# A decoder of six stages: cross-attention scales outputs instead of probabilities and projects in float32r, and self-attention turns its first half sooner

### What does this kernel compute?

```python
xn, ln = layernorm(x), layernorm(latents)
q  = ln @ Wq                                     # 128 -> 1024
kv = concatenate([xn @ Wkv, ln @ Wkv], axis=1)   # 256 rows, 128 -> 2048
qn, kn = rmsnorm(q, qn_g) * scale, rmsnorm(k, kn_g)   # per head of 64
sim  = einsum('bhid,bhjd->bhij', qn, kn)         # masked for the context keys
attn = softmax(sim, axis=-1)
out  = einsum('bhij,bhjd->bhid', attn, v)
return out @ Wout + bout
```

### What does the change do?

In cross-attention the probabilities stay unscaled; the reciprocal sums (one operation per item instead of four) are cut by GpSimd into three bfloat16 parts, transposed and spread by TensorE over the channels with a constant matrix, and VectorE multiplies the unscaled outputs by them in PSUM. The ten projections of an item use three float32r products of split operands each instead of one float32 product; GpSimd splits the operand of each item and ScalarE and VectorE the weights once. The rows of the mask lie on 32 partitions and not on one. VectorE copies transposed q, k ahead of v and of the scaling of q, k, and two small operations of VectorE stand two slots sooner. q and k lie in a ring of eight buffers instead of twelve. In self-attention `turn(..., 0)` moves from the start of a step to the step before, ahead of the q, k, v products.

```diff
@@ self_attention, tensor
             def body(t, p):
-                if live(i4, NB):
-                    turn(i4, b4, 0)
                 if live(i3, NB):
                     scores(i3, b3, 1)
...
                     last.then_inc(pv_ps, 1)
+                if live(i3, NB):
+                    turn(i3, b3, 0)
                 i, b = t - 1, (t - 1) % 2
@@ cross_attention, gpsimd
+            def split(i, b):
+                wait(pool, rd_s, i + 1)
+                wait(pool, rd3_p, i - 1)
+                wait(pool, rd3_s, i)
+                left = rden[:, b]
+                for n in range(3):
+                    part = rd3[:, b, NH1 * n:NH1 * n + NH1]
+                    wait(pool, part_s, i * 4 + 2 * n)
+                    cut = nc.gpsimd.tensor_copy(part, left)
+                    if n == 2:
+                        cut.then_inc(rd3_s, 1)
+                        break
+                    cut.then_inc(part_s, 1)
+                    wait(pool, part_s, i * 4 + 2 * n + 1)
+                    nc.gpsimd.tensor_tensor(rest[:, n], left, part, ALU.subtract).then_inc(part_s, 1)
+                    left = rest[:, n]
...
+                    if c == 5 and live(t - 1, NB):
+                        i, b = t - 1, (t - 1) % 2
+                        wait(pool, nT_s, i + 1)
+                        wait(pool, v_p, (i - 3) * 4)
+                        nc.gpsimd.tensor_copy(nTp[0][:, i % 4], nT[:, b]).then_inc(nTh_s, 1)
+                        wait(pool, nTh_s, i + 1)
+                        nc.gpsimd.tensor_tensor(nTp[1][:, i % 4], nT[:, b], nTp[0][:, i % 4].bitcast(F32), ALU.subtract
+                                                ).then_inc(nTp_s, 1)
@@ cross_attention, vector
-            nc.vector.tensor_scalar(mrow[0:1], mask8[:], -1.0, 1e30, ALU.add, ALU.mult).then_inc(prep, 1)
+            nc.vector.tensor_scalar(mrow[0:NB], mask8[:], -1.0, 1e30, ALU.add, ALU.mult).then_inc(prep, 1)
...
+                    if s == 0 and live(i5, NB):
+                        wait(dve, ex, i5 * 8 + 8)
+                        wait(dve, rd3_s, i5 - 1)
+                        nc.vector.reciprocal(rden[:, (p - 5) % 2], den[:, (p - 5) % 2]).then_inc(rd_s, 1)
...
-                    if s % 2 and live(i4, NB):
-                        h0 = 2 * (s - 1)
-                        wait(dve, ex, i4 * 8 + (s + 1))
-                        nc.vector.reciprocal(rden[:, b4, h0:h0 + 4], den[:, b4, h0:h0 + 4]).then_inc(rd_s, 1)
-                        wait(dve, rd_s, i4 * 4 + (s + 1) // 2)
-                        for h in range(h0, h0 + 4):
-                            last = nc.vector.tensor_scalar(prob[:, b4, h], prob[:, b4, h], rden[:, b4, h:h + 1], None,
-                                                           ALU.mult)
-                        last.then_inc(pn_s, 1)
+                    i, b, g = (t - 6, p, 1) if s == 2 else (i5, (p - 5) % 2, 0)
+                    if s in (2, 5) and live(i, NB):
+                        wait(dve, spread_p, i * 2 + g + 1)
+                        wait(dve, o_s, i * 2 + g + 1)
+                        wait(dve, y_p, i - 1)
+                        nc.vector.tensor_tensor(oT[:, b, 4 * g:4 * g + 4], tq_b[:].rearrange("p (c s) -> p c s", c=4),
+                                                o[:, b, 4 * g:4 * g + 4], ALU.mult).then_inc(oT_s, 1)
...
+                    if s == 3 and live(i5, NB):
+                        wait(dve, rd3_p, i5 + 1)
+                        wait(dve, spread_p, (i5 - 1) * 2)
+                        nc.vector.tensor_copy(rd3T[:, (p - 5) % 2], rd_ps).then_inc(rd3T_s, 1)
@@ cross_attention, tensor
+            def product(dst, i, src, c0):
+                for k, (m, n) in enumerate(((0, 0), (0, 1), (1, 0))):
+                    last = nc.tensor.matmul(dst, nTp[m][:, i % 4, src], w_p[n][:, c0:c0 + 512],
+                                            start=(k == 0), stop=(k == 2))
+                return last
...
+            def spread(i, b, g, i3):
+                if g:
+                    wait(pe, tq_a, i3 * len(TQ_ACT) + 1 if live(i3, NB) else NB * len(TQ_ACT))
+                    wait(pe, oT_s, i * 2 + 1)
+                else:
+                    wait(pe, tq_d, i3 * len(TQ_DVE) + 2 if live(i3, NB) else NB * len(TQ_DVE))
+                    wait(pe, oT_s, i * 2)
+                    wait(pe, rd3T_s, i + 1)
+                for n in range(4):
+                    last = nc.tensor.matmul(tq_b[:, 128 * n:128 * n + 128], K.spread_of[:, 4 * g + n, :], rd3T[:, b],
+                                            start=True, stop=True)
+                last.then_inc(spread_p, 1)
...
-                        wait(pe, pn_s, i5 * 4 + (s // 2 + 1))
+                        wait(pe, ex, i5 * 8 + 2 * (s // 2) + 2)
...
+                    if s == 2 and live(i6, NB):
+                        spread(i6, b6, 1, i3)
+                    if s == 5 and live(i5, NB):
+                        spread(i5, b5, 0, i3)
...
-                        nc.tensor.matmul(proj[c % 2][:], nT[:, b2, src], w[:, c0:c0 + 512], start=True, stop=True
-                                         ).then_inc(qk_p, 1)
+                        src, c0 = QK[c]
+                        product(proj[c % 2][:], i2, src, c0).then_inc(qk_p, 1)
...
+                        if c == 2:
+                            wait(pe, oT_s, i6 * 2 + 2)
+                        if c == 4:
+                            wait(pe, oT_s, i5 * 2 + 1)
...
+                    if s == 2 and live(i5, NB):
+                        wait(pe, rd3_s, i5 + 1)
+                        wait(pe, rd3T_s, i5)
+                        wait(pe, nT_s, min(t, NB))
+                        wait(pe, r_s, t - 6)
+                        nc.tensor.transpose(rd_ps, rd3[:, b5], K.identb[:]).then_inc(rd3_p, 1)
```

More of the change, by code:

```diff
@@ L109, in load_later @@
                  A["L1_xattn_" + w].rearrange("(p o) -> p o", o=1))
-    load(K.wx1_in, K.wq1[:], A["L1_xattn_Wq"])
-    load(K.wx1_in, K.wkv1[:], A["L1_xattn_Wkv"])
+    load(K.wx1_in, K.w_raw[:, 0:INNER], A["L1_xattn_Wq"])
+    load(K.wx1_in, K.w_raw[:, INNER:3 * INNER], A["L1_xattn_Wkv"])
     load(K.wx1_in, K.wout[:], A["L1_xattn_Wout"].rearrange("(c p) d -> p c d", p=128))
+    load(K.wx1_in, K.spread_of[:].rearrange("p c m -> p (c m)").bitcast(F32), A["c_spread_of"])
     load(K.wx1_in, K.bout[:], A["L1_xattn_bout"].partition_broadcast(128))
@@ L139, in load_stage @@
     K.qg = sb("qg_scaled", [128, 1])
-    K.wq1 = sb("wq1", [D, INNER])
-    K.wkv1 = sb("wkv1", [D, 2 * INNER])
+    K.w_raw = sb("w_raw", [D, 3 * INNER])
+    K.spread_of = sb("spread_of", [128, INNER // 128, 128], BF16)
     K.wout = sb("wout", [128, INNER // 128, D])
@@ L1130, in cross_attention @@
     NC = 6
-    QK = [(1, K.wq1, 0), (1, K.wq1, 512), (1, K.wkv1, 0), (1, K.wkv1, 512), (0, K.wkv1, 0), (0, K.wkv1, 512)]
-    V = [(1, INNER), (1, INNER + 512), (0, INNER), (0, INNER + 512)]
+    KV = INNER
+    QK = [(1, 0), (1, 512), (1, KV), (1, KV + 512), (0, KV), (0, KV + 512)]
+    V = [(1, KV + INNER), (1, KV + INNER + 512), (0, KV + INNER), (0, KV + INNER + 512)]
     QK_AT = {0: 0, 1: 1, 3: 2, 4: 3, 6: 4, 7: 5}
@@ L1160, in cross_attention @@
         nT = sb("nT", [D, 2, 2, S])
-        nT2 = sb("nT2", [D, 2, 2, S])
-        sq = sb("sq", [S, 2, 512])
+        nTp = [sb(f"nT_part{n}", [D, 4, 2, S], F32R) for n in range(2)]
+        w_p = [sb(f"w_part{n}", [D, 3 * INNER], F32R) for n in range(2)]
+        oT = K.w_raw[:, 0:2 * INNER].rearrange("p (b c s) -> p b c s", b=2, c=C)
+        sq = K.w_raw[:, 2 * INNER:3 * INNER].rearrange("p (b n) -> p b n", b=2)
         ss = sb("ss", [S, NC, 8])
@@ L1165, in cross_attention @@
         rs = sb("rs", [S, NC, 8])
-        qk = sb("qk", [S, 2, NC, 512])
+        RING = 8
+        qk = sb("qk", [S, RING, 512])
         v = sb("v", [S, 2, 2, INNER])
@@ L1174, in cross_attention @@
         probT = sb("probT", [S, 4, 4, S])
-        oT = sb("oT", [128, 2, C, S])
+        rd3 = sb("rden3", [S, 2, 128], BF16)
+        rest = sb("rden_rest", [S, 2, NH1])
+        rd3T = sb("rden3T", [128, 2, S], BF16)
+        o = sb("o", [128, 2, C, S])
         r = sb("r", [S, 2, D])
-        mask8 = sb("mask8", [1, NB, S], mybir.dt.uint8)
-        mrow = sb("mask_row", [128, NB, S], BF16)
-        onesr = sb("ones_row", [128, S], BF16)
+        mask8 = sb("mask8", [NB, S], mybir.dt.uint8)
+        mrow = sb("mask_rows", [128, S], BF16)
         Bk = K.bank
-        n_ps, y_ps = Bk[0][:, 0:256], Bk[0][:, 256:384]
+        n_ps, y_ps, rd_ps = Bk[0][:, 0:256], Bk[0][:, 256:384], Bk[0][:, 384:448].bitcast(BF16)
         proj, pT_b, tq_b, score, o_b = Bk[1:3], Bk[3], Bk[4], Bk[5:7], Bk[7]
-        mask_in, prep, prep2, mzero = sem("mask_in"), sem("prep"), sem("prep2"), sem("mask_zero")
+        mask_in, prep, mzero = sem("mask_in"), sem("prep"), sem("mask_zero")
         stat, agg, veps_s, rst, zn_s = sem("stat"), sem("agg"), sem("veps"), sem("rst"), sem("zn")
-        n_p, nT_s, nT2_s = sem("n_ps"), sem("nT"), sem("nT2")
```

(87 more changed lines are left out.)

16 lines of the change are left out of this document (7 added, 9 removed).

### What does the profiler show before the change?

One profiled execution on the slowest core, in us unless ns is written; L12 is line 12 of the kernel. 1 busy time (PEld: TensorE's weight loads), 2 busy tenths in 40 slices (PEclk: granted clock), 3 DMA queues, 4 the chain that ended last, 5 costly groups with the idle time before them and its releaser, 6 DMA issues. The chain is left out here.

```text
span 1891.0 us, 36528 instructions
## 1 busy us (share of the span) xinstructions
PE 1639.8 (87%) x12363; PEld 1171.1 (62%) x12393; DVE 1414.1 (75%) x3499; ACT 1059.2 (56%) x2760; POOL 886.6 (47%) x1241
## 2 busy tenths in 40 slices
PE   5888887579999976775999999999999999998565
PEld 3666667557777755662566666666666666666332
DVE  4777765755555558984998889888988898887586
ACT  3777771122222213333777777777777777775486
POOL 2444444200000013457766667666766666661287
PEclk9999996679999988996999999999999999999755
DMA  7200000000000000000000000000000000000000
GB/s 195 65 2 2 2 1 1 1 1 1 1 1 1 1 1 1 1 1 0 1 1 2 1 1 2 1 1 1 2 1 2 2 1 1 2 1 1 2 22 23
DMA packets 25898, 16.57 MB, mean 9 GB/s; under 512 B 4489, under 2 KB 25073, under 8 KB 25586
## 3 DMA queue, kind: packets, MB, share of 16 engines
q1 hardware_dynamic: 25714, 14.23, 2.8%
HBM read 12.13 MB, written 2.10 MB: 8 GB/s over the span
## 5 line engine op out<-in xcount | busy, mean ns | idle before, releaser
L1220 POOL TENSOR_TENSOR e_rs<-e_ssm,minus_half 128x8 f32<-128x8 f32 x192 | 339.8, 1770 | 16.0
L1387 ACT ACTIVATE e_prob<-psum,e_neg_max 128x256 f32<-128x256 f32 x512 | 235.9, 473 | 193.3 <-DVE e_neg_max L1272 131.6
L1272 DVE TENSOR_REDUCE e_neg_max<-psum 128x2 f32<-128x512 f32 x256 | 162.8, 677 | 75.8 <-PE psum L1465 75.8
L840 ACT ACTIVATE c_gate<-psum 128x512 f32<-128x512 f32 x112 | 67.0, 598 | 229.6 <-PE psum L850 229.6
L1218 POOL TENSOR_SCALAR e_ssm<-e_ss 128x8 f32<-128x8 f32 x192 | 58.4, 304 | 253.4 <-DVE e_ss L1292 253.3
L1506 PEld LDWEIGHTS psum<-ident,e_qk 128*128 128x128 f32 x768 | 93.7, 141 | 127.6 <-issue 121.0
L1482 PE MATMUL psum<-ident,e_prob 128*128 128x128 f32 x1024 | 161.9, 281 | 7.9 <-DVE e_probT L1278 7.7
L789 POOL TENSOR_TENSOR c_veps<-c_mv,eps 128x4 f32<-128x4 f32 x8 | 1.6, 202 | 326.4 <-DVE c_mv L823 326.4
L1286 DVE TENSOR_SCALAR e_prob<-e_prob,e_rden 128x256 f32<-128x256 f32 x512 | 146.9, 351 | 4.5
L371 ACT ACTIVATE a_prob<-psum,a_neg_max 128x128 f32<-128x128 f32 x512 | 142.1, 430 | 12.4 <-DVE a_neg_max L307 12.4
L1465 PE MATMUL psum<-e_kT,e_qT 64*128 64x256 f32 x1024 | 146.1, 404 | 0.0
(11 more groups left out here) (259 smaller groups left out, 3993.0 us busy)
## 6 DMA issues: line engine op xcount, KB each, us to landing
ctx_tok<-in_ctx SPq DMA_DIRECT2D x4, 512.0 KB, 8.3
out_dram<-f_xo SPq DMA_DIRECT2D x32, 64.0 KB, 1.5
x_tok<-in_x SPq DMA_DIRECT2D x4, 448.0 KB, 6.7
wkv<-in_L_xattn_Wkv SPq DMA_DIRECT2D x1, 1024.0 KB, 6.1
expert_of<-in_c_expert_of SPq DMA_DIRECT2D x1, 704.0 KB, 6.5
wg<-in_L_ffn_w_gate SPq DMA_DIRECT2D x1, 704.0 KB, 5.6
wu<-in_L_ffn_w_up SPq DMA_DIRECT2D x1, 704.0 KB, 6.8
wd<-in_L_ffn_w_down SPq DMA_DIRECT2D x1, 704.0 KB, 5.9
```

What stands on the lines that cost most here:

```text
L1220: nc.gpsimd.tensor_tensor(rs[:, c], ssm[:, c], K.half[:, 0:8], ALU.pow).then_inc(rs_s, 1)
L1272: nc.vector.tensor_reduce(neg_max[:, b4, h0:h0 + 3:2], score[odd][:].rearrange("q (h k) -> q h k", h=2), AX, ALU.max, negate=True).then_in ...
L1387: last = nc.scalar.activation(prob[:, b4, h], score[odd][:, 256 * n:256 * n + 256], ACT.Exp, bias=neg_max[:, b4, h:h + 1], accum_out=den[: ...
```

### How long did it take before?

| | before |
|---|---|
| median of 3 runs | 1889.94 us |
| the profiled execution | 1892.81 us, span 1891.0 us |
| TensorE / VectorE / ScalarE / GpSimd busy over the span | 87% / 75% / 56% / 47% |
| stretch 1200 to 1450 us (cross-attention): TensorE, VectorE, ScalarE, GpSimd busy | 248.80, 220.25, 184.60, 164.24 us |
| stretch 0 to 300 us (mostly self-attention): the same | 246.83, 203.64, 199.09, 135.87 us |
| granted TensorE clock in the two stretches | 1.00 and 0.98 |
| VectorE's scaling of probabilities, L1286 | 512 operations, 146.9 us, mean 351 ns |

### Did it help?

The edit hardly moved the run time (+0.37%).

The changed kernel took 1898.22 us (median of 6 runs, 1897.94 to 1900.12) against 1891.91 us for the kernel before (6 runs): the ratio is 1.0037, with a 95% interval of 1.0024 to 1.0050. It is slower, by 6.3 us in the medians and by 7.3 us in the profiled executions (spans 1898.3 and 1891.0 us).

The account below looks back on a forecast made before the run. It took TensorE as cross-attention's limit and, in self-attention, a ring with no engine full. Terms: 1890 - 22 (self-attention) - 22 (cross-attention) = 1846 us, between 1824 and 1872 in 8 of 10 cases.

Parts of the forecast that it names:

- less work of TensorE in cross-attention: Cross-attention: projections save 1.7 us, spreading and transposition add 1.0 us; net 0.7 us in each of 32 items, 22 us.
- the earlier turn in self-attention: Self-attention: turn ahead of q, k, v products starts ScalarE's copy 0.77 us sooner; 0.7 us for about 31 items, 22 us.
- TensorE is the limit, VectorE has slack: Cross-attention: TensorE busy 248.8 us in a stretch of 250, VectorE 220, so TensorE was taken as the limit.
- taking the scaling of probabilities: Cross-attention: sixteen scalings, 5.6 us of VectorE per item, go; buys slack and perhaps a few tenths of TensorE's stalls.
- The terms for TensorE's work: Cross-attention, per item: ten projections save 1.7 us; eight spreading matmuls and one transposition add 1.0 us; net 0.7 us.
- The split weights ahead of the stage: Ahead of cross-attention: splitting the weights costs about 4 us, and the changed mask row gives about that back.
- the danger: Self-attention: VectorE's work on q and k comes 0.9 us later; some gain may be lost through the second maxima.
- The way to the other side: Cross-attention TensorE waits 2.2 us per item and self-attention gains nothing: about 1938 us; slower by over 0.2% had chance 0.06.
- a ring in self-attention that gains nothing: Self-attention, in the slower case: the ring closes over VectorE instead, so the earlier turn gains nothing.

### Why was the prediction wrong?

The forecast was 1846 us (1824 to 1872), 44 us faster than before; measured were 1898.2 us, about 6 us slower. It counted 22 us for less work of TensorE in cross-attention and 22 us for the earlier turn in self-attention. Cross-attention took 12.5 us more instead, and the stages ahead of it 5.2 us less.

**The main cause.** The change took about 1 us of work per item from TensorE in cross-attention, and gave it 1.44 us per item of idle time in waits for VectorE (0.99 for a copy of v, 0.45 for a copy of transposed k). TensorE writes a projection into one of two PSUM banks, and the third projection of a step needs the bank from which VectorE copies v in slot 2. In VectorE's order the change put the new multiplication of the outputs (0.6 us) ahead of that copy, and 1.4 us of small operations (the scaled transposed inputs and the residual chain) ahead of the maxima of the same slot. The copy ended 4.8 us behind the scores instead of 3.6. Before, it had ended only 0.07 us ahead of the projection that needs its bank, so there was no slack to take the 1.2 us, and TensorE, idle for 0.13 us per item before (1.2 us in the 250), stood 0.99 us there in every item. With the multiplication alone put behind the copy the kernel took 1881.0 us instead of 1898.2, with the small operations alone put back (and what depends on them on TensorE and GpSimd) 1887.5 us, and with both 1872.2 us: the wait for v was gone, and the item fell from 27.54 to 26.50 us. No operation was taken away in these runs, so the changed kernel's loss is the order on VectorE, not the work that was added.

**"TensorE is the limit, VectorE has slack" was the step that failed.** Before the change TensorE was busy 248.8 us of 250 and VectorE 220; the forecast took from this that TensorE's work sets the time and that taking the scaling of probabilities, 5.6 us per item, from VectorE could only help. VectorE's busy time did fall, to 189 us, and TensorE waited for it nonetheless. The sum over a step says nothing of the copy that must be done by slot 3: VectorE was idle for 2.0 us in slot 4 while it had been late in slot 2, since it takes its instructions in their order. The Trainium skill, page "PSUM — Partial Sum Buffer", section "Engine vs sequencer instructions", calls the queues of ScalarE, VectorE and GpSimd "strict FIFO"; this trace agrees with it: the maxima of slot 2 ran 1.16 us behind their scores, with the three small operations of the residual in between, though they feed none of what the third projection waits for.

**The terms for TensorE's work came near, in part by luck.** Ten projections as three float32r products each were to save 1.7 us per item, at the 0.69 us in which the experts stage runs three such products. With float32 products put back, the item without its waits took 1.5 us more (27.60 against 26.10 us). But three products took 0.79 us here, 0.74 in a pair, so the products themselves save 1.0 us; the other 0.5 us come from shorter transpositions ahead of them, which the forecast did not count. Spreading and transposing the reciprocal sums was put at no more than 1.0 us and takes 0.47 us (0.19, 0.21 and 0.07). The net was to be 0.7 us and is 1.0 by these two terms (1.5 less 0.47), 0.9 by idle times (27.09 - 0.13 less 26.10). These differ because a wait costs more than its idle time: four turned blocks take 0.36 us up to the next projection where nothing is waited for, and 1.60 us ahead of the wait for v, 1.24 us more with 0.99 us of idle time shown. The split weights ahead of the stage, put at 4 us and given back by the mask, came out so: TensorE's first transposition stands 7.2 us behind the start of the stage instead of 6.7.

With the wait for v gone, cross-attention took 902.0 us against 916.5 before, a gain of 14.5 us where 22 were forecast. The item fell by 0.59 us instead of 0.7, because the wait of 0.46 us for transposed k ahead of the second spreading was left, and the forecast counted 32 items where 25 steps run at the steady pace (about 15 us); filling the pipeline took 0.7 us more and draining it 0.1 us less. Putting that spreading behind the projections of v moved the wait to the copies of turned probabilities (0.49 us) and left the time as it was, at 1871.3 us: VectorE's operations kept the same distances from each other, 0.82 us idle for ScalarE's squares among them, which fits a loop that closes over VectorE and ScalarE's squares by then, and not over what TensorE issues first. No run tests that ring.

**The earlier turn in self-attention was sized over four times too large.** The forecast took its 0.77 us head start nearly whole, 0.7 us per item; the step fell from 8.03 to 7.87 us, 0.16 us, 4 us over the 27 steps that run at this pace, and the next stage began 3.2 us sooner. The forecast named the danger and left it out of its sum: the q, k, v products now start 0.95 us later behind the weighted sums, VectorE's work on q, k and v comes later with them, and behind it on the same engine stand the reciprocal, the attention output and the residual for which TensorE's weighted sums wait. The ring had been closed by ScalarE and closed over VectorE now. With the reciprocal and the output (1.2 us) put ahead of that work, where VectorE was idle for 1.8 us, the step fell to 7.31 us and the kernel took 1884.7 us instead of 1898.2, so the turn's gain was there behind the second ring. The same code ahead of cross-attention ended between 843.4 and 846.8 us in six kernels, so gains of up to 3 us there are not read from one trace. This edit and the two of VectorE's order in cross-attention were not run together; added up, an estimate, they would give 1872.2 - 13.6, about 1859 us.

**The way to the other side that the forecast named was mostly the one that came.** It put waits of 2.2 us per item, through the multiplication on VectorE, the shared bank and a chain on GpSimd, and a ring in self-attention that gains nothing, at 1938 us, and gave all that is slower by over 0.2% a chance of 0.06. The waits were 1.44 us, GpSimd's chain had no part in them, and it did not name the small operations that the change put ahead of the maxima.

### What carries over to other kernels?

When two engines alternate in slots, work added to the one with slack can cost up to its full length if it stands ahead of the operation that frees the other's buffer: here 0.6 us of wait for an operation of 0.6 us, and 0.5 us for 1.4 us of small ones. List, for each slot, the last operation of each engine that another one waits for, what stands ahead of it, and by how much it is early now (0.07 us here); the busy shares do not show it. Removing a wait from a ring pays only down to the next ring, so trace that one through the rows, with the new order, before pricing the gain.

### What did the hardware show?

Four bfloat16 spreading matmuls of 128 columns with a new weight each took 0.19 to 0.21 us, 0.05 us each, at a granted clock of 1.00, half of what a float32 transposition of the same columns took (four in 0.43 us). A float32r projection of three products took 0.74 us in a pair and 0.79 us alone, against 0.86 us for one float32 product, and the four transpositions ahead of a single one ran 0.08 us shorter: splitting pays about 0.15 us per projection of 512 columns here, no more. In the experts stage three such products take 0.69 us, so a pace read in one stage was 0.05 to 0.10 us off in another. A wait of TensorE for another engine costs more than the idle time that the profile shows: 1.24 us from start to start for 0.99 us shown.
